# Layer 0 of a two-layer attention kernel: transposes by row tiles of 64 queries, two heads a group

## The edit

Layer 0 now turns two heads at a time, as layer 1 does: 64 rows of a block of queries go to the first bank, the other 64 to the second; ScalarE copies the first bank out and VectorE the second. Each transposes step waits until both engines have copied out the previous one. Every engine has a new order of steps, and the two banks of the projections are shared out anew. The loops of layer 0 begin on the first slot of a block of the instruction fetch.

```diff
-    TURNED = Turns(PAIRS, [((1, 1), 0), ((1, 3), 0), ((1, 2), 0), ((0, 1), 1), ((0, 2), 1), ((0, 0), 1), ((0, 3), 1), ((1, 0), 1)])
+    TURNED = Turns(PAIRS, [((1, 0), 0), ((0, 1), 1), ((0, 0), 1), ((1, 1), 1)])
-    TURNED_OUT_ACT = Turns(PAIRS, [((1, 0), 0), ((1, 2), 0), ((0, 2), 1), ((0, 0), 1)])
-    TURNED_OUT_DVE = Turns(PAIRS, [((1, 3), 0), ((0, 1), 1), ((0, 3), 1), ((1, 1), 1)])
+    TURNED_OUT_ACT = Turns(PAIRS, [((1, 1), 0), ((1, 0), 0), ((0, 1), 1), ((0, 0), 1)])
+    TURNED_OUT_DVE = Turns(PAIRS, [((0, 1), 1), ((0, 0), 1), ((1, 1), 1), ((1, 0), 1)])
-    R_BANK = {("AV", 0): 0, ("AV", 1): 1, ("G", 0): 0, ("G", 1): 0, ("K", 0): 1, ("K", 1): 0, "OUT": 0, ("Q", 0): 1, ("Q", 1): 1, ("V", 0): 1, ("V", 1): 1}
+    R_BANK = {("AV", 0): 0, ("AV", 1): 0, ("G", 0): 0, ("G", 1): 1, ("K", 0): 1, ("K", 1): 1, ("Q", 0): 1, ("Q", 1): 0, ("V", 0): 0, ("V", 1): 0, "OUT": 1}
...
-            over_rows(engine, PAIRS, UNROLL, pair, ahead=AHEAD, behind=1, hinted=hinted, stops=stops)
+            over_rows(engine, PAIRS, UNROLL, pair, ahead=AHEAD, behind=1, hinted=hinted, stops=stops, placed=nc)
...
-        def turned_out(engine, p, r, *heads):
-
-            odd = heads[0] % 2
-            wait(engine, t_ready[odd], (TURNED_OUT_ACT, TURNED_OUT_DVE)[odd].count(p, *((r, h) for h in heads)))
+        def turned_out(engine, p, r, *chunks):
+
+            wait(engine, t_ready[0], TURNED_OUT_ACT.count(p, *((r, chunk) for chunk in chunks)))
+            wait(engine, t_ready[1], TURNED_OUT_DVE.count(p, *((r, chunk) for chunk in chunks)))
...
-                for kc in range(KC):
-                    for qc in range(KC):
-                        last = nc.tensor.transpose(b_t[bank][:, kc * W + qc * P:kc * W + (qc + 1) * P], probs[:, r, h, qc, kc * P:(kc + 1) * P], m.ident[:])
+                pe.nop(nofuse=True)
+                for h in (2 * chunk, 2 * chunk + 1):
+                    for kc in range(KC):
+                        for qc in range(KC):
+                            for half in range(2):
+                                rows_of = slice(half * HALF, (half + 1) * HALF)
+                                at = ((h % 2 * KC + kc) * KC + qc) * HALF
+                                last = nc.tensor.transpose(m.turned[:, half, at:at + HALF], probs[rows_of, r, h, qc, kc * P:(kc + 1) * P], m.ident[rows_of, rows_of])
                 last.then_inc(t_mm, 1)
...
-                nc.scalar.activation(probs_t[:, r, h], b_t[T_BANK[r, h]][:].rearrange("p (a c) -> p a c", a=KC), ACT.Copy).then_inc(t_ready[0], 1)
+                of_half = lambda of: of.rearrange("p h a (c b j) -> p (h a c) b j", b=2, j=HALF)[:, :, 0]
+                nc.scalar.activation(of_half(probs_t[:, r, 2 * chunk:2 * chunk + 2]), m.turned[:, 0].rearrange("p (x j) -> p x j", j=HALF), ACT.Copy).then_inc(t_ready[0], 1)
...
-                nc.vector.tensor_copy(probs_t[:, r, h], b_t[T_BANK[r, h]][:].rearrange("p (a c) -> p a c", a=KC)).then_inc(t_ready[1], 1)
+                of_half = lambda of: of.rearrange("p h a (c b j) -> p (h a c) b j", b=2, j=HALF)[:, :, 1]
+                nc.vector.tensor_copy(of_half(probs_t[:, r, 2 * chunk:2 * chunk + 2]), m.turned[:, 1].rearrange("p (x j) -> p x j", j=HALF)).then_inc(t_ready[1], 1)
```

More of the change, by code:

```diff
@@ L625, in layer0 @@
     CHUNKS = NH0 // 2
[L626 to L631, removed]
@@ new lines, in layer0 @@
+    DIVIDED = Turns(PAIRS, [((1, 0), 0), ((1, 2), 0), ((1, 1), 0), ((0, 3), 1), ((0, 2), 1), ((0, 1), 1), ((1, 3), 1), ((0, 0), 1)])
+    QUERIES = Turns(PAIRS, [(1, 2), (0, 2)])
+    KEYS = Turns(PAIRS, [(0, 2), (1, 2)])
+    GATES = Turns(PAIRS, [(0, 1), (1, 2)])
+    VALUES = Turns(PAIRS, [(0, 2), (1, 1)])
+    SCORES = Turns(PAIRS, [((1, 1), 1), ((1, 0), 1), ((0, 1), 2), ((0, 0), 2)])
+    TURNED = Turns(PAIRS, [((1, 0), 0), ((0, 1), 1), ((0, 0), 1), ((1, 1), 1)])
+    ATTENDED = Turns(PAIRS, [(1, 0), (0, 1)])
@@ L639, in layer0 @@
+    QUERIES_HIGH = Turns(PAIRS, [(1, 2), (0, 2)])
+    KEYS_HIGH = Turns(PAIRS, [(0, 2), (1, 2)])
+    GATES_OUT = Turns(PAIRS, [(1, 1), (0, 1)])
+    VALUES_OUT = Turns(PAIRS, [(0, 2), (1, 1)])
     OUTPUT_HIGH = Turns(PAIRS, [(0, 0), (1, 0)])
-    EXPS = Turns(PAIRS, [((0, 3), 1), ((0, 0), 1), ((1, 0), 1), ((1, 3), 1), ((1, 1), 1), ((1, 2), 1), ((0, 2), 2), ((0, 1), 2)])
-    TURNED_OUT_ACT = Turns(PAIRS, [((1, 0), 0), ((1, 2), 0), ((0, 2), 1), ((0, 0), 1)])
-    TURNED_OUT_DVE = Turns(PAIRS, [((1, 3), 0), ((0, 1), 1), ((0, 3), 1), ((1, 1), 1)])
@@ L651, in layer0 @@
+    INVERSES = Turns(PAIRS, [((1, 3), 1), ((1, 2), 1), ((1, 0), 1), ((1, 1), 1), ((0, 2), 2), ((0, 3), 2), ((0, 0), 2), ((0, 1), 2)])
+    GATED = Turns(PAIRS, [(1, 0), (0, 1)])
+    OUTPUT_LOW = Turns(PAIRS, [(1, 0), (0, 1)])
+    R_BANK = {("AV", 0): 0, ("AV", 1): 0, ("G", 0): 0, ("G", 1): 1, ("K", 0): 1, ("K", 1): 1, ("Q", 0): 1, ("Q", 1): 0, ("V", 0): 0, ("V", 1): 0, "OUT": 1}
     with ExitStack() as ctx:
@@ L768, in pair @@
             def pair(t, k, has):
+                if has(2):
+                    normalise(t, k + 2, 0, 3)
+                if has(0):
+                    divide(t, k, 1, 0)
+                    divide(t, k, 1, 2)
+                if has(2):
+                    normalise(t, k + 2, 0, 4)
+                    normalise(t, k + 2, 1, 3)
+                    normalise(t, k + 2, 1, 4)
+                    normalise(t, k + 2, 1, 5)
+                    normalise(t, k + 2, 0, 5)
+                if has(0):
+                    divide(t, k, 1, 1)
+                if has(1):
+                    divide(t, k + 1, 0, 3)
                 if has(3):
-                    normalise(t, k + 3, 1, 0)
                     normalise(t, k + 3, 0, 0)
@@ L773, in pair @@
                 if has(1):
+                    divide(t, k + 1, 0, 2)
+                if has(3):
+                    normalise(t, k + 3, 1, 0)
+                    normalise(t, k + 3, 1, 1)
+                if has(1):
+                    divide(t, k + 1, 0, 1)
+                if has(3):
+                    normalise(t, k + 3, 0, 2)
+                if has(1):
+                    divide(t, k + 1, 1, 3)
                     divide(t, k + 1, 0, 0)
                 if has(3):
-                    normalise(t, k + 3, 1, 1)
-                    normalise(t, k + 3, 0, 2)
                     normalise(t, k + 3, 1, 2)
[L779 to L795, removed]
             pairs(pool, pair)
@@ L810, in queries @@
                 if j == 0:
-                    bank = 1
-                    if exists(p - 1):
-                        pe.wait_ge(v_ready, VALUES_OUT.count(p - 1, 1))
+                    pe.wait_ge(k_ready, KEYS_LOW.count(p, 1))
+                else:
+                    if exists(p - 2):
+                        pe.wait_ge(o_ready, GATED.count(p - 2, 0))
+                    elif exists(p - 2):
+                        pe.wait_ge(v_ready, VALUES_OUT.count(p - 2, 1))
+                    elif exists(p - 2):
+                        pe.wait_ge(g_ready, GATES_OUT.count(p - 2, 0))
                     elif exists(p - 3):
                         pe.wait_ge(o_ready, GATED.count(p - 3, 1))
[L816 to L819, removed]
                     elif exists(p - 1):
[L821 to L824, removed]
+                        pe.wait_ge(v_ready, VALUES_OUT.count(p - 1, 0))
+                    elif exists(p - 1):
+                        pe.wait_ge(q_ready, QUERIES_LOW.count(p - 1, 1))
+                both_rows(b_r[R_BANK["Q", j]], [w[:, 0, j] for w in m.wqk], k).then_inc(q_mm, 1)
             def keys(t, k, j):
@@ L830, in keys @@
                 if j == 0:
[L831 to L839, removed]
                     if exists(p - 1):
-                        pe.wait_ge(g_ready, GATES_OUT.count(p - 1, 0))
+                        pe.wait_ge(g_ready, GATES_OUT.count(p - 1, 1))
                     elif exists(p - 3):
                         pe.wait_ge(y_ready, p - 2)
-                    elif exists(p - 2):
-                        pe.wait_ge(g_ready, GATES_OUT.count(p - 2, 1))
-                both_rows(b_r[bank], [w[:, 1, j] for w in m.wqk], k).then_inc(k_mm, 1)
+                    elif exists(p - 1):
+                        pe.wait_ge(q_ready, QUERIES_LOW.count(p - 1, 0))
+                    elif exists(p - 1):
+                        pe.wait_ge(k_ready, KEYS_LOW.count(p - 1, 1))
+                    elif exists(p - 1):
+                        pe.wait_ge(k_ready, KEYS_LOW.count(p - 1, 0))
+                else:
+                    pe.wait_ge(k_ready, KEYS_LOW.count(p, 0))
+                both_rows(b_r[R_BANK["K", j]], [w[:, 1, j] for w in m.wqk], k).then_inc(k_mm, 1)
             def values(t, k, r):
@@ L851, in values @@
                 if r == 0:
[L852 to L858, removed]
-                else:
[L860 to L866, removed]
+                    pe.wait_ge(q_ready, QUERIES_LOW.count(p, 1))
+                else:
+                    pe.wait_ge(g_ready, GATES_OUT.count(p, 0))
                 for c in range(KC):
```

(203 more changed lines are left out.)

95 lines of the change are left out of this document (14 added, 81 removed).

## What the kernel has to compute

```python
x = (pair_rep - mu) * jax.lax.rsqrt(var + EPS) * ln_w + ln_b
q = proj(wq)
k = proj(wk)
v = proj(wv)
g = jax.nn.sigmoid(proj(wg_w) + wg_b.reshape(1, NH, C, 1, 1))
bias = jnp.einsum('hc,bcij->bhij', wb, x)
scores = jnp.einsum('bhcij,bhcik->bhijk', q, k) * scale + bias[:, :, None, :, :]
a = jax.nn.softmax(scores, axis=-1)
o = g * jnp.einsum('bhijk,bhcik->bhcij', a, v)
o = o.transpose(0, 2, 1, 3, 4).reshape(B, C * NH, H_Z, W_Z)
return jnp.einsum('oc,bcij->boij', wrep_w, o) + wrep_b.reshape(1, C_Z, 1, 1)
```

## The kernel as it stood

| quantity | value |
|---|---|
| time, median of 3 runs | 4658.87 us |
| profiled execution, its own time | 4655.87 us |
| profiled execution, span | 4654.1 us |
| TensorE matmul busy | 4429.2 us (95%) |
| VectorE busy | 3867.1 us (83%) |
| ScalarE busy | 3707.1 us (80%) |
| GpSimd busy | 3621.2 us (78%) |
| one pair of layer 0 (TensorE starts the same step of two pairs at 1500.14 and 1518.12 us) | 17.98 us |

### One profiled run, no edit

The page is one execution under the profiler, slowest core; times in us unless marked ns, Lnnn a source line. Parts: engine busy times, 40 slices in busy tenths (PEclk is TensorE's granted clock), DMA queues, the critical chain, the costliest instruction groups (busy, mean ns, idle before and its releaser), DMA issues. The chain is left out here.

```text
span 4654.1 us, 156931 instructions
## 1 busy us (share of the span) xinstructions
PE 4429.2 (95%) x47159; PEld 3529.1 (76%) x47159; DVE 3867.1 (83%) x12844; ACT 3707.1 (80%) x11384; POOL 3621.2 (78%) x6054
## 2 busy tenths in 40 slices
PE   5666999999999999999999989999999999999998
PEld 1224777777777777777777768888888888888887
DVE  5443888889888998889888978888888888888887
ACT  2225888888888888888888868888888888888886
POOL 3443888898888888888888847777777777777776
PEclk7778999999999999999999989999999999999999
DMA  9996111111111111111111111111111111111111
GB/s 354 355 352 230 56 55 63 54 63 55 61 57 58 60 55 62 54 63 54 63 54 63 54 48 47 57 54 54 54 54 54 54 54 54 54 57 56 56 54 36
DMA packets 237493, 383.62 MB, mean 82 GB/s; under 512 B 18804, under 2 KB 156664, under 8 KB 225016
## 3 DMA queue, kind: packets, MB, share of 16 engines
q1 hardware_dynamic: 237304, 381.64, 24.3%
HBM read 309.22 MB, written 72.35 MB: 82 GB/s over the span
## 5 line engine op out<-in xcount | busy, mean ns | idle before, releaser
L1772 POOL TENSOR_SCALAR l_probs<-l_probs,l_inv 128x256 f32<-128x256 f32 x2048 | 949.3, 486 | 430.2 <-DVE l_inv L1673 429.6
L739 POOL TENSOR_SCALAR l_probs<-l_probs,l_inv 128x256 f32<-128x256 f32 x2048 | 942.6, 482 | 103.4 <-DVE l_inv L1166 103.1
L1574 ACT ACTIVATE l_probs<-bank,l_neg_max 128x256 f32<-128x256 f32 x2048 | 945.8, 488 | 91.8 <-DVE l_neg_max L1667 89.6
L1066 ACT ACTIVATE l_probs<-l_probs,l_neg_max 128x256 f32<-128x256 f32 x2048 | 1014.1, 499 | 0.4 <-DVE l_neg_max L1158 0.3
L1158 DVE CUSTOM_DVE_ANT_0 l_probs<-bank,bias 128x256 f32<-128x256 f32 x2048 | 743.1, 419 | 4.0 <-PE bank L904 2.5
L1683 DVE TENSOR_TENSOR l_probs_t<-bank,bias 128x512 f32<-128x512 f32 x1024 | 659.2, 686 | 70.5 <-PE bank L1494 65.2
L1667 DVE TENSOR_REDUCE l_neg_max<-bank 128x2 f32<-128x512 f32 x1024 | 661.1, 678 | 2.5 <-PE bank L1478 2.5
L957 PE MATMUL bank<-ident,l_probs 128*128 128x128 f32 x4096 | 614.9, 278 | 0.3 <-ACT l_probs_t L1105 0.3
L957 PEld LDWEIGHTS bank<-ident,l_probs 128*128 128x128 f32 x4096 | 467.0, 141 | 136.3 <-issue 49.8
L995 PE MATMUL bank<-l_probs_t,l_v 128*64 128x256 f32 x4096 | 498.5, 385 | 0.7 <-ACT l_probs_t L1105 0.7
L1574 ACT ACTIVATION_READ_ACCUMULATOR l_probs<-bank,l_neg_max 128x1 f32 x2048 | 449.9, 220 | 0.0
(11 more groups left out here) (207 smaller groups left out, 13753.4 us busy)
## 6 DMA issues: line engine op xcount, KB each, us to landing
fp_x<-in_x_dram SPq DMA_DIRECT2D x32, 1024.0 KB, 5.9
fp_ln_w<-in_L_conv_ln_w_dram SPq DMA_DIRECT2D x32, 1024.0 KB, 8.3
fp_ln_b<-in_L_conv_ln_b_dram SPq DMA_DIRECT2D x32, 1024.0 KB, 10.6
l_x<-in_x_dram SPq DMA_DIRECT2D x128, 256.0 KB, 3.0
l_ln_w<-in_L_conv_ln_w_dram SPq DMA_DIRECT2D x128, 256.0 KB, 3.3
l_ln_b<-in_L_conv_ln_b_dram SPq DMA_DIRECT2D x128, 256.0 KB, 3.5
x<-l_y SPq DMA_DIRECT2D x128, 256.0 KB, 2.0
l_x<-x SPq DMA_DIRECT2D x128, 256.0 KB, 2.9
```

The lines of the kernel that those rows point to most:

```text
L739: last = nc.gpsimd.tensor_scalar(probs[:, r, h, c], probs[:, r, h, c], inv[:, r, h, c:c + 1], 1.0, ALU.mult, ALU.mult)
L1066: last = nc.scalar.activation(probs[:, r, h, c], probs[:, r, h, c], ACT.Exp, bias=neg_max[:, r, h, c:c + 1], scale=-1.0, accum_out=total[: ...
L1574: last = nc.scalar.activation(probs[:, h, c], b_s[h % 4][:, c * W:(c + 1) * W], ACT.Exp, bias=neg_max[:, h, c:c + 1], accum_out=total[:, h ...
L1772: last = nc.gpsimd.tensor_scalar(probs[:, h, c], probs[:, h, c], inv[:, h, c:c + 1], 1.0, ALU.mult, ALU.mult)
```

## On the chip

Change in run time: +1.5%.

The kernel after the change takes 4724.6 us (median of 4 runs, 4715.18 to 4739.29) against 4658.66 us before (4652.19 to 4661.58): a ratio of 1.0152, 95% interval 1.0138 to 1.0165. It is 66 us slower. The profiled execution of after has a span of 4730.1 us.

What follows compares the result with a forecast made beforehand. TensorE was taken to bound layer 0's 128 pairs of 17.98 us; transposes save 0.2 us a pair, shape changes take back half, leaving 13 to 15 us: 4644 us against 4658.66 measured before, range 4590 to 4695.

Steps and rivals of the forecast that it cites:

- TensorE alone set the pace: Layer 0: TensorE busy 500 of 500 us, so its gain or loss per pair counts 128 times if other engines keep up.
- busy share, some 89%: Layer 0's other engines: evictions keep number and size, so their loads were to stay near 89%.
- 0.2 us less a pair from the transposes: Layer 0 transposes: 0.83 us instead of 0.88 for two heads, so 0.2 us less a pair, 26 us in all.
- half of it taken back by changes of shape: TensorE's new order in layer 0: shape changes take back half the gain, leaving some 0.1 us a pair, 13 to 15 us.
- three steps from scores into 128-row work: TensorE in layer 0: scores go straight into 128-row projections three times, estimated at 0.1 us each.
- strongest way to a slower end: Before TensorE's transposes: single buffer and in-order queues cost some 0.35 us a pair, about 4700 us; slower overall had chance 0.28.

## Review

### Why the prediction was wrong

The main cause of the measured 66 us (4724.6 us instead of 4658.66) is a new loop of waits, once in each pair of rows. The residual sum of pair p releases the loads of pair p+4; GpSimd's new order puts the first normalising steps of that pair, which need the loads, just where they have not landed, and behind them in the same queue the division for which TensorE's next transposes wait. GpSimd stood still 221 us between 600 and 2600 us, and TensorE 82 us for that division. With that one division moved ahead of the normalising steps the kernel took 4625.9 us instead of 4724.6; with the loads asked for earlier and all compute orders untouched, 4606.2 us. Either edit alone turns the loss of 1.5% into a gain of 0.6% or 1.1%.

- **The prediction had TensorE alone set the pace, as long as the others keep up.** This held before and did not after. I judged the others by their busy share, some 89%, and took the 11% for slack. But GpSimd was no busier afterwards (438 us of 500, against 447); what counted was where in its queue its waiting stood. The step that failed is this one: I priced the new order by TensorE's transitions and not by what stands behind each wait in the other queues. It could have been seen: in GpSimd's new order the division of row 0, head 2 comes straight behind the first normalising steps of pair k+3, and the trace of before already had 74 us of waiting for the load at those steps. Asking for the loads earlier in the kernel before gained nothing (4656.2 us against 4654.2), so the wait costs only where something urgent stands behind it.
- **It had 0.2 us less a pair from the transposes, half of it taken back by changes of shape.** The direction was right, the sizes too small. With the wait removed a pair takes 17.66 us against 17.96 to 17.98 before, 0.3 us less, which over 128 pairs is 38 to 41 us; I had booked 13 to 15. From start to start, on average over 80 pairs, the transposes take 2.19 us a pair in the kernel with the loads asked for first and 3.27 before, 1.08 us less; projections and scores, which change shape more often now, take 11.69 and 10.93, 0.76 us more. Booked were some 0.24 less (four groups of 0.64 us for eight of 0.35) and 0.14 more. Both prices were read beside 128-row matmuls: after the change three of the four groups stand beside scores and take 0.46 to 0.52 us, and before it the groups behind scores took 0.41. Of the three steps from scores into 128-row work, which I added as a new cost, two were there before:

```profile
1506.30 0.28 PE L904 MATMUL bank<-l_k_high,l_q_low 64*128 64x256 f32 x2
1506.51 0.66 PE L957 MATMUL bank<-ident,l_probs 128*128 128x128 f32 x4
```

  These two rows are of the timeline of TensorE before: scores, then 128-row transposes, 0.21 us apart. In the kernel after, the 64-row group follows scores after 0.12 us. With the old form put back into the new order, where ScalarE and VectorE each copy out a whole head, the kernel took 4806.8 us, 82 us more than after although its TensorE no longer waited, and a pair took 19.23 us: the new order pays only with the new form, which is worth 1.57 us a pair there (19.23 less 17.66). The new form in the old order was not tried. The Trainium skill, page "TensorEngine Tiling (Array Packing)", section "Key Properties", says that changing the tiling mode drains TensorE; the 0.21 us at the change of rows against 0.12 us without one agree with that.
- **Its strongest way to a slower end: the single buffer and the new queues make TensorE wait 0.35 us a pair, about 4700 us.** The single buffer is the one pair of banks that ScalarE and VectorE both must empty before the next transposes. The place, a wait of TensorE ahead of its transposes, came true, but by luck: what it waited for was the division, about 0.9 us of idle time a pair. The single buffer had no part that shows: with the division moved, or the loads asked for earlier, the pair of banks is the same, and with the loads first TensorE is busy for 499.97 of 500 us.
- **The placing of the loops** stood in no term. Placing means that the code of a loop begins on the first slot of a block of the instruction fetch. Without it the kernel after took 4737.5 us (4724.6 with it, and the ranges overlap); with the loads asked for first, 4692.5 us against 4606.2 with it. A part of the change that no term had was worth 86 us as soon as TensorE was the limit again.

The sum: TensorE idle 109 us in the stretches from 480 to 2700 us, less the 38 to 41 us that form and order save, makes 68 to 71 us; the medians differ by 66, the two profiled executions by 76 (spans of 4730.1 and 4654.1 us). In these the first residual of layer 0 starts at 470.8 us after the change and at 484.3 before, the last at 2835.5 and 2759.3: 18.62 us a pair against 17.91, 90 us in all, less 13.5 us by which the first comes earlier. What follows the last residual takes 1895 us in both.

One part of the loop is the time of the loads: 3.0 to 3.5 us from issue to landing at 256 KB. For the GpSimd path of DMA the Trainium skill, page "DMA: Bandwidth & Descriptors", section "Anatomy of one DMA — SWDGE (gpsimd) path", has a fit of 2.0 us plus bytes over 436 GB/s. An estimate by it is 2.6 us for 256 KB; these loads go through SyncE's queue, the trace is above the estimate, and the trace decides.

### What to carry to other kernels

When a change reorders several queues, write down for each engine what stands directly behind each step that waits for a load, and follow that item to the engine that sets the pace; a busy share of 89% says nothing about it. A load that is released by the end of a step and feeds the front of the same pipeline closes a loop: ask for the load ahead of the store and of everything that it does not depend on, and keep urgent short steps ahead of the one that waits for it. And where a wait hides other parts of a change, take it away before judging them: two of the parts here, form with order and the placing, were worth some 40 and 86 us, and while the wait stood the first did not show at all and the second with 13 us that are not clear of noise.

### What the runs showed of the hardware

In the two kernels with the new order whose loops were not placed on the first slot of a fetch block, ScalarE paused once in each turn of the loop, 27 times in 2000 us for 3.9 us on average (4.4 us with the loads first), with "issue" as the only reason given. With placed loops the pause is absent, and the kernels differ in nothing else. The kernel before has no such pause although its loops were not placed either, so an unplaced loop need not have it. That it hangs on where the code of a loop happens to lie is a guess that no run here tests.

VectorE's subtraction for the low part of the output took 778 ns on average before and 1101 ns after at the same shape, and GpSimd's addition of ln_b 960 ns before and 762 ns after. The subtraction's median was 886 ns after and 715 ns with the loads asked for first, where VectorE's own order is the same: the duration of one instruction is not fixed by its shape, and a change in another queue can move it. What it depends on was not isolated.
